# Second cross-attention of a two-layer block: the query path issued by pairs of token tiles, and the sigmoid table loaded one copy later

## The diff under test

- The query path works on pairs of tiles (four) in place of halves (two): products, values, maximum, subtraction, exponential, transposes, copy and numerators, each with a semaphore count per pair. The products of a half go to two PSUM banks.
- TensorE: the first half's transposes for the statistics come one unit earlier, the first pair's query products before the last expert unit. The first pair's transposes come ahead of the bias rows and the old residual; `weight_columns(2)` goes behind the residual of the first half; the other pairs' transposes alternate with numerators.
- ScalarE: the first pair's exponential is ahead of the copies of the keys' products, its transposes' copy ahead of `weight_columns(2)`; the three other pairs follow `weight_columns(2)`.
- VectorE: the first half's statistics come before the last gating unit, and the first pair's values and maximum before the second half's sum of experts.
- ScalarE loads the sigmoid table behind the first residual copy, not ahead of the attention's copies, and copies the second residual before it normalises the first.

```diff
@@ -344,6 +344,9 @@
         def nd_bank(h, k):
             return bank[6 + h] if k == 0 else bank[h]
+
+        def query_bank(h, k):
+            return bank[((0, 6), (1, 7))[h][k]]
         def columns_bank(h, k):
             return bank[((4, 5), (6, 4))[h][k]]
@@ -654,14 +657,24 @@
             act.activation(wp_t[:, :], B("wpT"), ACT.Copy, scale=tg[:, G_XATTN1:G_XATTN1 + 1]).then_inc(wp_ready, 1)
             act.activation(bp_t[:, :], A("bp", 1), ACT.Copy, scale=tg[:, G_XATTN1:G_XATTN1 + 1]).then_inc(wp_ready, 1)
             act.activation(table_load[:, 1:2], row[0:1, 0:1], ACT.Exp)
+            def exponential(h, k):
+                act.wait_ge(q_sub, h * BPH + k + 1)
+                act.activation(pair(qe[h], k), pair(qe[h], k), ACT.Exp).then_inc(qe_ready, 1)
+
+            def query_columns(h, k):
+                evac(pair(qeT[h], k), pair(bank[4 + k], k), qeT_mm, h * BPH + k + 1, qeT_ready)
+
+            exponential(0, 0)
             for k in range(BPH):
                 evac(kv_raw[:, k, :, :].rearrange("p h d -> p (h d)"), bank[2 + k][:, 0:HALVES * (D + 1)],
                      kv_mm, k + 1, kv_raw_ready)
+            query_columns(0, 0)
             weight_columns(2)
-            for h in range(HALVES):
-                act.wait_ge(q_sub, h + 1)
-                act.activation(qe[h][:, :], qe[h][:, :], ACT.Exp).then_inc(qe_ready, 1)
-                evac(qeT[h], bank[4 + h][:, :], qeT_mm, h + 1, qeT_ready)
+            exponential(0, 1)
+            query_columns(0, 1)
+            for k in range(BPH):
+                exponential(1, k)
+                query_columns(1, k)
             def residual(h):
                 evac(tiles(x4, h).rearrange("p t d -> p (t d)"), bank[2 + h][:, :], x4_read, h + 1, x4_ready)
@@ -677,12 +690,12 @@
                 for k in range(BPH):
                     evac(pair(aoT[h], k), pair(columns_bank(h, k), k), aoT_mm, h * BPH + k + 1, aoT_ready)
-            act.activation(table_load[:, 0:1], row[0:1, 0:1], ACT.Sigmoid)
             attention_columns(0)
             attention_columns(1)
             residual(0)
+            act.activation(table_load[:, 0:1], row[0:1, 0:1], ACT.Sigmoid)
+            residual(1)
             normalise_residual(0, range(0, 2))
-            residual(1)
             normalise_residual(0, range(2, TILES))
             normalise_residual(1, range(0, 2))
             evac(half(y0, 0), bank[6][:, :], xT_mm, 5, xT_ready)
@@ -1066,6 +1079,14 @@
                 dve.wait_ge(late_gated, LATE * HALVES + h + 1)
                 dve.tensor_tensor(half(yT, h), bank[2 + h][:, :], half(y0, h), ALU.add).then_inc(yT_ready, 1)
+            def experts_statistics(h):
+
+                dve.wait_ge(yN_mm, h + 1)
+                for t in range(TILES):
+                    m = step(dve.bn_stats(stats[:, h, t, :], bank[4 + h][:, t * D:(t + 1) * D]))
+                dve.wait_ge(dve_step, m)
+                moments(h)
+
             def projection_weights():
                 dve.wait_ge(pb_in, 16)
@@ -1084,6 +1105,8 @@
             projection_weights()
             gate_unit(GATED)
             for p in range(GATED, UNITS):
+                if p + 1 == UNITS - 1:
+                    experts_statistics(0)
                 if p + 1 < UNITS:
                     gate_unit(p + 1)
                 if split(UNIT[p][0]):
@@ -1099,32 +1122,31 @@
                 elif p == UNITS - 4:
                     experts_sum(0)
-            def experts_statistics(h):
-
-                dve.wait_ge(yN_mm, h + 1)
-                for t in range(TILES):
-                    m = step(dve.bn_stats(stats[:, h, t, :], bank[4 + h][:, t * D:(t + 1) * D]))
-                dve.wait_ge(dve_step, m)
-                moments(h)
-
-            wide = [128, TILES * HEADS, HD]
-
-            def q_values(h):
+            wide = [128, TPB * HEADS, HD]
+
+            def q_values(h, k):
                 dve.wait_ge(bias_in, 16)
                 dve.wait_ge(rstd_ready, 5 + h)
-                dve.wait_ge(q_mm, h + 1)
-                for t in range(TILES):
-                    k = slice(t * D, (t + 1) * D)
-                    n = dve.scalar_tensor_tensor(out=qe[h][:, k], in0=bank[h][:, k], scalar=rstd[:, h, t:t + 1],
+                dve.wait_ge(q_mm, h * BPH + k + 1)
+                for t in range(k * TPB, (k + 1) * TPB):
+                    at = slice(t * D, (t + 1) * D)
+                    n = dve.scalar_tensor_tensor(out=qe[h][:, at], in0=query_bank(h, k)[:, at],
+                                                 scalar=rstd[:, h, t:t + 1],
                                                  in1=bq_rows[:, :], op0=ALU.mult, op1=ALU.add)
                 n.then_inc(q_read, 1)
-            def q_less_max(h):
-                dve.wait_ge(q_read, h + 1)
-                link(dve.tensor_reduce(qmax[h][:, :], by_head(qe[h]), X, ALU.max))
-                dve.tensor_tensor(by_head(qe[h]), by_head(qe[h]), qmax[h][:, :].unsqueeze(2).broadcast_to(wide),
-                                  ALU.subtract).then_inc(q_sub, 1)
+            def pair_max(h, k):
+                return qmax[h][:, k * TPB * HEADS:(k + 1) * TPB * HEADS]
+
+            def q_max(h, k):
+                dve.wait_ge(q_read, h * BPH + k + 1)
+                dve.tensor_reduce(pair_max(h, k), by_head(pair(qe[h], k)), X, ALU.max).then_inc(qmax_ready, 1)
+
+            def q_less_max(h, k):
+                dve.wait_ge(qmax_ready, h * BPH + k + 1)
+                dve.tensor_tensor(by_head(pair(qe[h], k)), by_head(pair(qe[h], k)),
+                                  pair_max(h, k).unsqueeze(2).broadcast_to(wide), ALU.subtract).then_inc(q_sub, 1)
             def nd(h, k):
                 return nd_bank(h, k)[:, 0:TPB * (NUM + DEN)].rearrange("p (t c) -> p t c", c=NUM + DEN)
@@ -1155,13 +1177,15 @@
                 return step(dve.tensor_reduce(row_size[:, h * TILES:(h + 1) * TILES], tiles(x4, h), X, ALU.max,
                                               apply_absolute_value=True))
-            experts_statistics(0)
+            q_values(0, 0)
+            q_max(0, 0)
             experts_sum(1)
-            q_values(0)
+            q_less_max(0, 0)
             experts_statistics(1)
-            q_less_max(0)
-            q_values(1)
-            q_less_max(1)
+            for h, k in ((0, 1), (1, 0), (1, 1)):
+                q_values(h, k)
+                q_max(h, k)
+                q_less_max(h, k)
             for h in range(HALVES):
                 attended(h)
             for h in range(HALVES):
@@ -1528,6 +1552,15 @@
                                         ident[:, :])
                 last.then_inc(yN_mm, 1)
+            def query_products(h, k):
+                pe.wait_ge(wqc_ready, 1)
+                pe.wait_ge(wT_ready, 2)
+                pe.wait_ge(yT_ready, h + 1)
+                for t in range(k * TPB, (k + 1) * TPB):
+                    last = mm(query_bank(h, k)[:, t * D:(t + 1) * D], half(yT, h)[:, t * D:(t + 1) * D], wqc[:, :],
+                              start=True, stop=True)
+                last.then_inc(q_mm, 1)
+
             def gate_columns(h):
                 pe.wait_ge(lg_read, h + 1)
                 pe.wait_ge(gate_ready, h + 1)
@@ -1562,8 +1595,10 @@
             z_unit(10)
             z_unit(11)
             for p in range(GATED, UNITS):
-                if p == UNITS - 3:
+                if p == UNITS - 4:
                     experts_to_tokens(0)
+                if p == UNITS - 1:
+                    query_products(0, 0)
                 y_unit(p)
                 if p + NB < UNITS:
                     z_unit(p + NB)
@@ -1581,23 +1616,28 @@
                 last.then_inc(kv_mm, 1)
-            def query_products(h):
-                pe.wait_ge(wqc_ready, 1)
-                pe.wait_ge(yT_ready, h + 1)
-                for t in range(TILES):
-                    last = mm(bank[h][:, t * D:(t + 1) * D], half(yT, h)[:, t * D:(t + 1) * D], wqc[:, :],
-                              start=True, stop=True)
-                last.then_inc(q_mm, 1)
-
             pe.wait_ge(const_late, 1)
-            pe.wait_ge(wT_ready, 2)
-            query_products(0)
+            def query_columns(h, k):
+                pe.wait_ge(qe_ready, h * BPH + k + 1)
+                if h == 1 and k == 0:
+                    pe.wait_ge(wT_ready, IC)
+                if h == k == 0:
+                    pe.wait_ge(var_ready, 5)
+                if h == 0 and k == 1:
+                    pe.wait_ge(var_ready, 6)
+                if h == 1:
+                    pe.wait_ge(qeT_ready, k + 1)
+                for t in range(k * TPB, (k + 1) * TPB):
+                    last = pe.transpose(bank[4 + k][:, t * D:(t + 1) * D], qe[h][:, t * D:(t + 1) * D], ident[:, :])
+                last.then_inc(qeT_mm, 1)
+
+            query_products(0, 1)
             experts_to_tokens(1)
             for k in range(BPH):
                 key_products(k)
-            pe.wait_ge(var_ready, 5)
-            weight_columns(2)
```

(44 more changed lines are left out.)

## What the kernel has to compute

```python
def _L1_xattn_ref(x, y, Wq, bq, Wk, bk, Wv, bv, Wp, bp):     # 16 heads of 8 channels
    q = softmax(_heads(x @ Wq.T + bq), axis=-1)
    k = softmax(_heads(y @ Wk.T + bk), axis=-1)
    v = _heads(y @ Wv.T + bv)
    k_cumsum = jnp.sum(k, axis=-2, keepdims=True)
    D_inv = 1.0 / jnp.sum(q * k_cumsum, axis=-1, keepdims=True)
    kv = jnp.einsum('bhnd,bhne->bhde', k, v)
    out = q + jnp.einsum('bhnd,bhde->bhne', q, kv) * D_inv
    return out.transpose(0, 2, 1, 3).reshape(B, N, C) @ Wp.T + bp

x = x + tanh(g_xattn[0]) * L0_xattn(layernorm(x), ctx)
x = x + tanh(g_ffn[0]) * L0_ffn(layernorm(x))                 # 8 experts, top 2
x = x + tanh(g_xattn[1]) * L1_xattn(layernorm(x), ctx)        # the change acts here
x = x + tanh(g_ffn[1]) * L1_ffn(layernorm(x))                 # 4-bit weights, sigmoid gate
```

## The kernel as it stood

| | |
|---|---|
| time, median of 3 runs | 133.08 us (132.74 to 133.09) |
| time of the profiled execution | 133.81 us |
| span of the profiled execution | 132.1 us |
| TensorE (PE) busy | 114.9 us, 87% |
| VectorE (DVE) busy | 112.2 us, 85% |
| ScalarE (ACT) busy | 82.2 us, 62% |
| GpSimd (POOL) busy | 32.7 us, 25% |
| share of the chain that ended last | PE 68%, ACT 16%, DVE 9%, issue 3%, POOL 1% |
| last product of the experts ends | 74.77 us |
| second projection's first half | 87.33 to 88.23 us |

### One profiled run, no edit

The page is one execution under the profiler, slowest core; times in us unless marked ns, Lnnn a source line. Parts: engine busy times, 40 slices in busy tenths (PEclk is TensorE's granted clock), DMA queues, the critical chain, the costliest instruction groups (busy, mean ns, idle before and its releaser), DMA issues.

```text
span 132.1 us, 1951 instructions
## 1 busy us (share of the span) xinstructions
PE 114.9 (87%) x582; PEld 82.6 (63%) x582; DVE 112.2 (85%) x328; ACT 82.2 (62%) x163; POOL 32.7 (25%) x58
## 2 busy tenths in 40 slices
PE   6999989999999999999999998895899950059990
PEld 4778767558565687888665677794788610046760
DVE  5778989879998979969987599778899899899872
ACT  3355377636665757889336243756868999990750
POOL 2005700360346920023000357445011021100000
PEclk9999999999999999999999999999999999555999
DMA  4999000000218942331000000000000000000004
GB/s 112 242 413 384 30 0 0 0 0 5 78 43 248 362 156 82 122 109 60 27 5 0 0 0 2 0 5 0 2 0 0 0 2 0 0 0 0 0 5 159
DMA packets 4413, 8.76 MB, mean 66 GB/s; under 512 B 417, under 2 KB 1825, under 8 KB 4146
## 3 DMA queue, kind: packets, MB, share of 16 engines
q1 hardware_dynamic: 4400, 8.63, 18.8%
q10 hardware_dynamic: 2, 0.00, 0.0%
HBM read 8.07 MB, written 0.56 MB: 65 GB/s over the span
## 4 chain that ended last, share of the span: by engine, by line
PE 68%; ACT 16%; DVE 9%; issue 3%; POOL 1%; DVEq 0%; ACTq 0%
PE bank L1341 9%; PE bank L1514 8%; PE bank L1463 6%; PE bank L1465 6%; PE bank L1468 5%; PE bank L1494 4%; PE bank L1711 3%; DVE amax_g L1203 3%; ACT ng L703 3%; PE bank L1367 2%; ACT wexp L720 2%; PE bank L1361 2%; PE bank L1362 2%; PE bank L1636 2%; PE bank L1347 2%
## 5 line engine op out<-in xcount | busy, mean ns | idle before, releaser
L594 ACT ACTIVATE hidden<-bank 128x512 f32<-128x512 f32 x32 | 18.5, 594 | 14.6 <-PE bank L1468 14.4
L1341 PE MATMUL bank<-zero 128*128 128x256 f16 x103 | 17.4, 330 | 10.8 <-ACT ng L743 9.5
L1341 PEld LDWEIGHTS bank<-zero 128*128 128x128 f16 x103 | 11.8, 118 | 14.9 <-ACT ng L743 10.4
L1463 PE MATMUL bank<-xhi,we_hi 128*128 128x512 f32 x32 | 17.1, 533 | 0.0
L1465 PE MATMUL bank<-xhi,we_lo 128*128 128x512 f32 x32 | 12.6, 395 | 0.0
L440 POOL TENSOR_TENSOR rstd<-var,neg_half 128x4 f32<-128x4 f32 x7 | 7.1, 1014 | 20.8 <-DVE var L804 20.7
L1468 PE MATMUL bank<-xlo,we_hi 128*128 128x512 f32 x32 | 12.0, 395 | 0.0
L1514 PE MATMUL bank<-hidden,wexp 128*128 128x512 f32 x24 | 11.9, 592 | 0.0
L453 POOL TENSOR_TENSOR we_lo<-wexp,we_hi 128x256 fp32r<-128x256 f32 (+1 forms) x8 | 8.0, 1007 | 11.8 <-DVE gate L975 8.6
L1046 DVE TENSOR_TENSOR low_parts<-hidden,high_parts 128x512 fp32r<-128x512 f32 x12 | 9.4, 785 | 0.9 <-ACT high_parts L600 0.8
L1040 DVE TENSOR_TENSOR hidden<-hidden,q_exp 128x512 f32<-128x512 f32 x12 | 8.7, 739 | 0.7 <-DMA q_exp<-gates 0.5
(11 more groups left out here) (285 smaller groups left out, 292.6 us busy)
## 6 DMA issues: line engine op xcount, KB each, us to landing
wexp<-in_experts SPq DMA_DIRECT2D x2, 1024.0 KB, 8.9
q_exp<-gates SPq DMA_DIRECT2D x6, 256.0 KB, 3.2
q_soft<-gates SPq DMA_DIRECT2D x6, 256.0 KB, 3.5
wq<-in_lpbq SPq DMA_DIRECT2D x1, 576.0 KB, 10.8
stream<-in_x SPq DMA_DIRECT2D x2, 256.0 KB, 4.0
xn<-gates SPq DMA_DIRECT2D x1, 512.0 KB, 7.1
x<-gates SPq DMA_DIRECT2D x1, 512.0 KB, 7.9
pa<-in_packa SPq DMA_DIRECT2D x1, 325.5 KB, 3.0
```

The lines of the kernel that those rows point to most:

```text
L594: act.activation(ge[p % NB][:, :], bank[4 + p % NB][:, :], ACT.Gelu).then_inc(gelu_done, 1)
L1341: mm(bank[b][:, 0:256], zero16[:, 0:128], zero16[:, 0:256], start=True, stop=True)
L1463: mm(out_, w_hi[e][:, k], half(xhi, h), start=True, stop=False)
```

## Measured

Run time went up by 1.7%.

The change made the kernel slower: 135.48 us as the median of 4 executions (134.75 to 136.0) against 132.91 us (132.68 to 133.09), a ratio of 1.0168 with a 95% interval of 1.014 to 1.0197. The two medians lie 2.57 us apart; the ratio, which is the smaller measure, gives 2.2 us. The profiled execution of after took 135.43 us with a span of 133.6 us.

What follows compares the result with a forecast made beforehand. The prediction took TensorE to bound the kernel where the change acts. It added 1.0 us up to the projection and 0.4 us for table load and second residual copy, then a serial chain: 134.4 us, range 133.5 to 135.2.

Steps and rivals of the forecast that it cites:

- The exponential waits behind the weight copies, and the projection starts 1.0 us late.: Query path: ScalarE's second-pair exponential waits for TensorE's first-half residual; projection starts near 88.4 instead of 87.33 us, +1.0.
- The query pair ahead of the last expert product delays the second sum of experts, and the residual ends 0.36 us later.: Before the residual: TensorE idles some 0.4 us for the delayed sum, residual ends near 80.8 instead of 80.44 us.
- Behind the residual, 0.48 for weight transposes, 0.9 for copies, 0.4 for the exponential, then 5.7 us of TensorE to the projection.: Residual to projection: second pair's transposes start near 82.7 us, then about 5.7 us of TensorE work instead of 6.88.
- Pairs overlap TensorE with ScalarE and take waits off.: Between first query transposes and projection at 87.33 us: two waits of about 0.75 us mostly vanish.
- The table load of 1.28 us does not fit the gap of 1.16 us: +0.4 us.: ScalarE before the normalised tiles: load, formerly hidden, exceeds its idle gap, and second residual copy goes ahead too: +0.4 us.
- After that the chain is serial to the end,: Behind the table load and residual copies: the chain runs serially to the kernel's end; no further time is added.
- The strongest way to a faster kernel: ScalarE's wait costs only pairs' slack, projection starts half a microsecond earlier, table load fits its gap: 132.5 us; faster 0.10.

## Afterwards

### Why the prediction was right in its direction and short in its size

The main cause of the slower time is the place of the third group of weight transposes: they were moved behind the residual on TensorE while their copies stayed ahead of the second pair's exponential on ScalarE, whose stream is in order. With them put back, and the first pair's query transposes behind the bias rows for it, the projection of the attention's output starts 0.90 us earlier, where the old kernel has it. That kernel takes 133.73 us, 0.38% more than before measured beside it, where the full change took 135.48 us (1.68% more), and 134.83 us (1.16% more) when measured again. The forecast was 134.4 us, in a range of 133.5 to 135.2: the median of 135.48 lies 0.28 us above that range, while 1.0168 times 132.91 us is 135.1 and the second measurement is 134.83, both inside.

- *The exponential waits behind the weight copies, and the projection starts 1.0 us late.* Right: ScalarE waited 2.87 us for the weights' transposes, and the projection starts 0.92 us later, counted from the first half's sum of experts.
- *The query pair ahead of the last expert product delays the second sum of experts, and the residual ends 0.36 us later.* Right in kind, too small. The second sum itself came 0.98 us later. Three things lie in it: the pair's products on TensorE (0.46 us in the chain), the transposes of the first sum, which come one unit earlier and now wait for it (TensorE's weight loads stood idle for 0.53 us), and VectorE's order, which took the second sum up only behind the first pair's maximum. The end of the residual, counted the same way, moved by 0.86 us (11.06 against 10.20). With the products and VectorE's order put back, but not those transposes, the second sum came 0.66 us and the projection 0.61 us earlier.
- *Behind the residual, 0.48 for weight transposes, 0.9 for copies, 0.4 for the exponential, then 5.7 us of TensorE to the projection.* Each too large: the chain of waits has 0.34, 0.87 and 0.31 us, and 5.36 us (87.41 - 82.05). These errors cancelled the one on the front, so the 1.0 us came out well partly by luck.
- *Pairs overlap TensorE with ScalarE and take waits off.* Right in kind. The two waits of some 0.75 us are in the old chain of waits, but TensorE itself stood idle for only 0.33 us in each, as products of the old residual filled the rest. With the weights put back, 11.57 us pass from the second sum to the projection against 12.53 before, a gain of 0.96 us, just what the late sum costs (0.98). The pairing is worth about as much as its early start costs.
- *The table load of 1.28 us does not fit the gap of 1.16 us: +0.4 us.* Right in kind, smaller: the load and the order of the residual copies, changed alone on the kernel before, moved the transposes of the normalised tiles by 0.24 us; put back in the changed kernel they returned 0.14 us. In the trace the load takes 1.28 us, starts 0.01 us behind the copy before it, and the next activation starts at 91.17, 0.01 us behind the load's end, and takes 0.20 us. The Trainium skill, page "ScalarE: Activation LUTs", section "What ACT_TABLE_LOAD costs", gives about 1.28 us for the load itself and adds a drain of some 1.4 us to each switch. The trace agrees with the first figure and shows no such drain.
- *After that the chain is serial to the end,* with no further term. This is the step that failed. Where the clock stays up it holds: from the first normalised transposes to the multiplier of the next part's gate weights pass 8.80 us in the old kernel and 8.81 us in the changed one. But the later load, with the second residual copy now ahead of the normalised tiles, lengthens TensorE's idle gap ahead of their transposes from 1.78 to 2.02 us, and behind it the granted clock fell from 2.4 to 1.2 GHz in one profiled execution; by their mean clock 4 of the 10 executions of the changed kernel had such a fall. Those took 135.69 us in the mean, the six others 134.74. In two profiles of the changed kernel, one with the fall and one without, that multiplier is reached 33.71 and 32.48 us behind the first sum of experts: 1.23 us more. With five more filler products in that gap the transposes stayed where they were, none of 12 executions fell, and the kernel took 134.19 us. With the late load alone on the kernel before, the gap was 2.02 us too, and 4 of 10 executions fell, where the kernel before fell in 0 of 43.

The sum by what was measured: 0.92 us to the projection and 0.24 us for the table load are the fixed 1.16 us; the fall adds 0.95 us (135.69 - 134.74) in two of five executions, 0.4 us in the mean. That makes 1.5 us against 1.3 forecast (134.4 - 133.08); the 0.16 us too much for the table load hid a part of the missing term. The first measurement says 2.2 us by its ratio (1.68% of 132.91), 2.57 us by its medians, and the second, on another chip, 1.5 us (1.16% of 133.27). What made the first four executions longer still, by 0.7 us by the ratio and 1.0 us by the medians, stays open; two of them had the fall, and the two without it took 134.75 and 135.52 us.

The strongest way to a faster kernel did not come about: ScalarE's wait of 2.87 us reached TensorE as an idle stretch of 0.82 us ahead of the second pair's transposes, and the load was not hidden. Whether the pairs would win with both the weights and the start of the query path put back, no run shows.

### What to carry to other kernels

When work is moved on one in-order engine, look at where its consumer stands in the other engine's stream: a producer moved back without its consumer holds everything behind the consumer, here three exponentials behind two copies of weights whose products start only at 125 us. Finer pieces gain only what they don't spend on being started early; here the early start of the first pair delayed the second sum of experts by 0.98 us, as much as the pairing gave (0.96). Before a table load is slid into a gap, compare its length and that of the copies behind it with the gap, and look at what TensorE does meanwhile, whose clock may fall behind a gap that has grown.

### What the runs showed of the hardware

With TensorE's idle gap ahead of the normalised transposes at 1.79 us or less the granted clock fell in none of the executions measured, with the gap at 2.02 us in part of them. In the kernel before, the changed kernel with the table load put back, and the changed kernel with more filler products, the gaps were 1.78, 1.79 and 1.48 us, and the clock fell in 0 of 60 executions. In the changed kernel, in it with the weights or the front of the query path put back, and in the kernel before with the late table load alone, the gap was 2.02 us, and it fell in 10 of 40. Among these four kernels the share ranged from 1 of 10 to 4 of 10; why isn't settled. One of the ten falls was profiled, from 1.00 to 0.50 some 0.6 us behind the end of the gap; the nine others are known by the mean clock of the execution. The kernels also differ in what TensorE does around the gap, so the length of the gap is the likely cause and not a shown one. The Trainium skill, page "TensorE: Matmul & The Clock Gate", section "Why this matters for your kernels", asks that TensorE be kept from longer idle gaps between bursts of products, lest its throughput drop in mid-kernel. The trace shows such a drop, but behind a gap of 2.02 us, which is shorter than those that the row warns of. The Trainium skill, page "TensorE: Matmul & The Clock Gate", section "What's actually happening", says that one kernel can have a different number of slow products at its start from run to run. Here the executions of the changed kernel differed in mid-kernel, 4 of 10 with the fall.
